# Mixing 16 images in one matmul on half the array, and what moves behind it

## The chip, the core and the metric

The kernel runs on one core of a Trainium2 chip. The metric is the device time in microseconds of one execution. The kernel before takes 2175.64 us in the median of 3 runs (2174.15 to 2178.89). The profile is of one execution of 2174.5 us, in which the time from the first to the last instruction (the span) is 2172.7 us. TensorE's engine is called PE in the profile, and its weight loads PEld; VectorE is DVE, ScalarE is ACT, GpSimd is POOL, and SP issues the DMAs.

## The reference

A layer of a Fourier neural operator, on 16 images of 256 x 256 points and 64 channels in float32:

```python
kernel = kernel_real + 1j * kernel_imag                     # (20, 20, 64, 64)
fft = jnp.fft.rfftn(points, axes=(1, 2))                    # points: (16, 256, 256, 64)
idx1 = jnp.concatenate([jnp.arange(H - M1 // 2, H), jnp.arange(0, M1 // 2)])
modes = fft[:, idx1, :M2, :]                                # 20 x 20 low modes
modes = jnp.einsum('xyij,bxyj->bxyi', kernel, modes)
spec = jnp.zeros((B, H, Wr, C), dtype=fft.dtype)
spec = spec.at[:, idx1, :M2, :].set(modes)
ifft = jnp.fft.irfftn(spec, s=(H, W), axes=(1, 2))
return ifft + points @ w_lin.T + points
```

Each of the 20 x 20 kept modes has a complex 64 x 64 matrix of its own, by which the 64 channels of all 16 images are multiplied.

## The kernel before

The work has three stages, one after the other. The forward stage (0 to 662 us) reads all images once and makes their low modes by matmuls with tables of cosines and sines; it runs with the loads. The mixing stage (662 to 759 us), which the change touches, multiplies the modes. The inverse stage (759 us to the end) reads the images again, adds the linear part and stores the result.

The mixing stage goes over 20 half-rows of modes, q = 0 to 19; an even q is a positive frequency ("plus", buffer 0), an odd q a negative one ("minus", buffer 1). For each q:

- SP loads 20 complex 64 x 64 matrices, 640 KB, into kbuf; `turn_kernels` (L367) turns them on PE in ten transposes of 128 x 128 into three banks, and ACT and DVE copy these out (L183) into lbuf.
- `mix` (L442) multiplies. For each of 20 kx the stationary operand is the 128 x 64 matrix (real and imaginary rows together). The moving operand is 16 columns of mstat, the real and the imaginary part of 8 images; two matmuls, one for each half of the images, go to the two halves of the array (tile positions 0 and 64) and so to two halves of a bank's partitions. Each float32 matmul is two records in the trace: 40 matmuls are 80 records.
- ACT copies the plus result out (`take_plus`, L597).

For each pair k of half-rows, `combine` (DVE, L675 to L677) adds and subtracts plus and minus, from 128 partitions (2 halves of the images x 64 channels) into yrow, which holds a cosine row and a sine row. `spread` (PE, L455) turns yrow, for each row in four transposes of 128 x 104 into a bank of its own; ACT copies row 0 and DVE row 1 into spec (L189).

The order is written out by hand. PE's `step(k)` is: turn 2k+1, mix 2k, turn 2k+2, spread(k) with both rows, mix 2k+1. Both mixes of a step wait for combine(k) (`ysum_in`), since they overwrite what it reads. Each engine works through its own queue in order; on DVE a step is combine(k), two copies of turned kernels, `take_spread(k)` for row 1. Steps 2 to 8 are a loop.

Of the kernel before, what the change touches and what calls it, by code (L numbers as in the profile page):

```python
# [28 lines left out]
F32 = mybir.dt.float32  # L29
ALU = mybir.AluOpType  # L30

P = 128
H = W = 256
C = 64
KX = 20
KP = 11
ROWS = 2 * KP - 1
# [11 lines left out]
HALF = 64  # L49
CLASS = 32  # L50
MODES = 2 * KX
# [16 lines left out]
def spectral_conv(nc, x, k_re, k_im, w_lin, t_h, t_w, t_id, t_iw, t_ih, out):  # L68
    NB = x.shape[0]
    BH = NB // 2  # L70
    with ExitStack() as ctx:
# [29 lines left out]
        kbuf = [stage_two(2 * KN) for _ in range(2)]  # L101
        lbuf = [stage_two(KX * C) for _ in range(2)]
        mstat = [stage_two(MW) for _ in range(2)]
        yrow = stage_two(2 * BH * HALF)
        yplus = stage_two(KX * NB)

        held = sb("held", [P, 2 * KP * MW], F32)
        modes = held[:]
# [3 lines left out]
        hrow = spec[:, 0:16 * W]  # L112
        hcol = spec[:, 16 * W:16 * W + 2 * ROWS * C]

        xt = sb("xt", [P, 4, UNIT], F32)
        copies = sb("copies", [PAIR, 2, HALF], F32)
        rows_now = sb("rows_now", [P, 2, UNIT], F32)
# [58 lines left out]
            src = bank[2 + j % 4][:].rearrange("p (q g m) -> p q g m", q=4, g=4)[:, :, :, 0:ROWS]  # L176
            return copy(sub(hcol, wh * ROWS * C + 4 * (j % 4), [[1, 4], [16, 4], [C, ROWS]]), src)  # L177

        K_BANKS, MIX_BANKS, S_BANKS = (0, 1, 2), (3, 4), (5, 6)

        def put_kernels(copy, j, buf):
            n = min(UNIT, KX * C - UNIT * j)
# [2 lines left out]
        def put_spread(copy, c, row):  # L185

            ky = (0, 10)[c] if isinstance(c, int) and c < 2 else c - 1
            src = bank[S_BANKS[row]][0:PAIR, :].rearrange("p (i e c) -> p i e c", e=2, c=C)
            return copy(sub(spec[0:PAIR, :], (ky + 10 * row) * C,  # L189
                            [[ROWS * C, BH // 2], [BH // 2 * ROWS * C, 2], [1, C]]), src)  # L190

        def put_modes(copy, b, part):

# [91 lines left out]
        @block.gpsimd  # L285
        def _(pool):
            pool.memset(w_nat[:], 0.0).then_inc(w_zeroed, 1)
            pool.memset(copies[:], 0.0)
            pool.memset(credit[:, 0:1], 0.0).then_inc(now_used, 3)
            for s in range(SLOTS_3):  # L290
                pool.memset(credit[:, 3 + s:4 + s], 0.0).then_inc(stored[s], 16)
            pool.wait_ge(h_done, NB * (TILES // 2))
            pool.memset(yrow, 0.0).then_inc(zeroed, 1)
            pool.wait_ge(modes_in, 2 * NB)

            def stationary(q, buf, at):

                wait(pool, mix_done, q - 1)
                pool.tensor_copy(mstat[buf], modes[:, bass.ds(at * MW, MW)]).then_inc(mstat_in, 1)

            stationary(0, 0, 0)
            stationary(1, 1, KP + 10)
            with pool.Fori(1, 10) as k:
                stationary(2 * k, 0, k)
                stationary(2 * k + 1, 1, k + KP)

            pool.wait_ge(s_act, KP)
            pool.wait_ge(s_dve, KP - 1)

            def copy_group(n, v, image, odd, after):  # L310

                if not (isinstance(n, int) and n < 2):
                    pool.wait_ge(iw_done, n - 1)
                for r in range(2):
                    src = sub(spec[HALF * odd:HALF * odd + MODES, :], image * (ROWS * C) + 4 * v + 2 * r,
                              [[1, 2], [C, ROWS]])
                    dst = sub(copies[HALF * r:HALF * r + MODES, :, :], v % 2 * HALF, [[CLASS, 2], [1, ROWS]])
                    pool.wait_ge(*(after if r == 0 else (copies_in, 2 * n + 1)))
                    pool.tensor_copy(dst, src).then_inc(copies_in, 1)  # L319

            def rows_of(m, wq, par):

                pool.wait_ge(now_used, 2 * m + 1)
                pool.wait_ge(copies_in, 2 * GROUPS + 4 * m)
                pool.nop(nofuse=True)
                src = sub(rows_all[0:ROWSPEC, :], par * WCLASS * C + wq * UW, [[WCLASS, C], [1, UW]])
                dst = sub(rows_now[0:ROWSPEC, :, :], wq % 2 * UNIT, [[UW, C], [1, UW]])
                pool.tensor_copy(dst, src).then_inc(now_in, 1)  # L328

            def inverse(b, par, image, last=False):  # L330

                pool.wait_ge(b_in, (b + 1) * GROUPS)
                for wq in range(TILES // 2):
                    m = b * (TILES // 2) + wq
                    rows_of(m, wq, par)
                    if last:
                        if wq == 0:
                            pool.memset(credit[:, 1:2], 0.0).then_inc(copies_in, 2 * GROUPS)
                        continue
                    for v in range(2 * wq, 2 * wq + 2):  # L340
                        n = (b + 1) * GROUPS + v
                        copy_group(n, v, image, 1 - par, (now_in, m + 1) if v % 2 == 0 else (copies_in, 2 * n))

            for n in range(GROUPS):
                copy_group(n, n, 0, 0, (copies_in, 2 * n) if n else (mstat_in, 2 * (KP - 1)))
            with pool.Fori(0, BH - 1) as i:
                inverse(2 * i, 0, i)
                inverse(2 * i + 1, 1, i + 1)
            inverse(NB - 2, 0, BH - 1)
            inverse(NB - 1, 1, None, last=True)  # L350
# [3 lines left out]
        def _(pe):  # L354
# [77 lines left out]
            def mix(q, c):  # L432

                q, buf = q
                pe.wait_ge(kt_act, 2 * q + 2)
                pe.wait_ge(kt_dve, q + 1)
                pe.wait_ge(mstat_in, q + 1)
                if c is not None:
                    pe.wait_ge(ysum_in, c + 1)
                for kx in range(KX):  # L440
                    for half in range(2):
                        last = pe.matmul(bank[MIX_BANKS[buf]][half * C:(half + 1) * C, kx * NB:(kx + 1) * NB],  # L442
                                         lbuf[buf][:, kx * C:(kx + 1) * C],
                                         sub(mstat[buf], kx * 2 * NB + half * BH, [[NB, 2], [1, BH]]),
                                         start=True, stop=True, tile_position=(0, half * C))
                last.then_inc(mix_done, 1)

            def spread(c):

                pe.wait_ge(ysum_in, c + 1)  # L450
                for row in range(1 if isinstance(c, int) and c == 0 else 2):
                    wait(pe, (s_act, s_dve)[row], c - row)
                    for i in range(BH // 2):
                        at = (row * BH + 2 * i) * HALF
                        last = pe.transpose(bank[S_BANKS[row]][0:PAIR, i * P:(i + 1) * P],  # L455
                                            yrow[:, at:at + PAIR], ident[:])
                    last.then_inc(s_done, 1)

            def step(k):
                turn_kernels((2 * k + 1, 1), k + 1)  # L460
                mix((2 * k, 0), k)
                if not (isinstance(k, int) and k == 9):
                    turn_kernels((2 * k + 2, 0), k + 2)
                spread(k)
                mix((2 * k + 1, 1), k)

            mix((0, 0), None)
            turn_kernels((2, 0), 2)
            mix((1, 1), None)
            pe.wait_ge(zeroed, 1)  # L470
            spread(0)
            pe.wait_ge(w_ready, 1)
            pe.wait_ge(inv_in, 2 * 16)
            step(1)
            with pe.Fori(2, 9) as k:
                step(k)
            step(9)
            spread(10)


            def turn_x(Q, t, half):
# [78 lines left out]
        def _(act):  # L560
# [33 lines left out]

            def take_plus(k):
                act.wait_ge(mix_done, 2 * k + 1)
                act.copy(yplus, bank[MIX_BANKS[0]][:, 0:KX * NB]).then_inc(plus_in, 1)  # L597

            def step(k):
                kernels(2 * k + 1, 1)  # L600
# [28 lines left out]
        def _(dve):  # L629
# [19 lines left out]
            def combine(c):  # L649


                wait(dve, s_done, 2 * c - 1)
                minus = bank[MIX_BANKS[1]][:]
                cos_row = sub(yrow, 0, [[HALF, BH], [1, MODES]])
                sin_re, sin_im = (sub(yrow, BH * HALF + ri, [[HALF, BH], [2, KX]]) for ri in range(2))

                def both(y):
                    return sub(y, 0, [[1, BH], [BH, MODES]])

                def one(y, ri):  # L660
                    return sub(y, ri * BH, [[1, BH], [NB, KX]])

                if isinstance(c, int) and c == 0:
                    dve.wait_ge(mix_done, 1)
                    dve.wait_ge(zeroed, 1)
                    dve.tensor_copy(cos_row, both(bank[MIX_BANKS[0]][:])).then_inc(ysum_in, 1)
                elif isinstance(c, int) and c == 1:
                    dve.wait_ge(mix_done, 2)
                    dve.tensor_copy(cos_row, both(minus))
                    dve.tensor_scalar(sin_im, one(minus, 0), -1.0, None, ALU.mult)  # L670
                    dve.tensor_copy(sin_re, one(minus, 1)).then_inc(ysum_in, 1)
                else:
                    dve.wait_ge(plus_in, c - 1)
                    dve.wait_ge(mix_done, 2 * c)
                    dve.tensor_tensor(cos_row, both(yplus), both(minus), ALU.add)  # L675
                    dve.tensor_tensor(sin_im, one(yplus, 0), one(minus, 0), ALU.subtract)
                    dve.tensor_tensor(sin_re, one(minus, 1), one(yplus, 1), ALU.subtract).then_inc(ysum_in, 1)  # L677

# [95 lines left out]
```

## Time and profile before

| | |
|---|---|
| median of 3 runs | 2175.64 us |
| profiled execution | 2174.5 us, span 2172.7 us |
| mean granted clock of PE | 0.957 of 2.4 GHz |
| busy over the span | PE 1932.2, PEld 1395.2, DVE 694.8, ACT 898.6, POOL 223.5 us |
| mixing stage | 662.28 us (first mix) to 759.00 us (first copy of the inverse) |

Busy time counts from a record's start to its end. Matmuls are pipelined, so one record of 200 ns does not mean that a record is finished every 200 ns; the rate is read from a piece of the chain, its time over its count of records. In a row of the chain the three entries are the start, the time that the piece adds to the chain, and what it is. The granted clock is given as a share: 1.00 is 2.4 GHz, 0.50 is 1.2 GHz. A wait for several semaphores is put down to the one whose engine was last seen at work, which need not be the right one.

### The profile page before, as it was taken

What the parts mean: (1) busy time and instruction counts of PE and PEld (TensorE: products, weight loads), DVE (VectorE), ACT (ScalarE), POOL (GpSimd) and SP (SyncE); (2) the same over time, 40 slices, a digit from 0 to 9 for tenths busy, and PEclk for the clock granted to TensorE, in tenths of its full rate; (3) what the DMA queues carried; (4) which work ended last, traced back from release to release, by engine and by line L of the source; (5) the groups of instructions that cost most, each with busy time, mean ns of one, the idle gap of its engine ahead of it and who ended that gap; (6) DMA issues with size and microseconds to landing.
All of it is one profiled execution on the core that took longest, in us unless ns stands there. A gap on an engine that the chain in (4) does not pass through costs nothing.

```text
span 2172.7 us, 129253 instructions
## 1 busy us (share of the span) xinstructions
PE 1932.2 (89%) x56797; PEld 1395.2 (64%) x56797; DVE 694.8 (32%) x1200; ACT 898.6 (41%) x1566; POOL 223.5 (10%) x673
## 2 busy tenths in 40 slices
PE   4767767667669989999999999999999999999998
PEld 1433323324338867777777777777777777777777
DVE  0101001001012334444444444444444444444444
ACT  1333323323332224444444444444444444444444
POOL 0000000000001121111111111111111111111100
PEclk7989899988988979999999999999999999999999
DMA  9999999999995749999999999999999999999998
GB/s 397 421 422 422 422 422 422 422 422 422 422 364 111 186 181 384 387 388 390 386 387 388 388 389 388 388 390 389 387 390 388 389 389 387 388 388 387 389 387 317
DMA packets 163314, 819.57 MB, mean 377 GB/s; under 512 B 64493, under 2 KB 64853, under 8 KB 64981
## 3 DMA queue, kind: packets, MB, share of 16 engines
q1 hardware_dynamic: 163285, 819.16, 96.6%
q8 instruction: 21, 0.34, 0.1%
q14 instruction: 8, 0.07, 0.0%
HBM read 550.67 MB, written 268.44 MB: 377 GB/s over the span
## 4 chain that ended last, share of the span: by engine, by line
PE 78%; DMA 17%; issue 2%; ACT 1%; SPq 1%; POOL 0%; DVE 0%; ACTq 0%; DVEq 0%; POOLq 0%
PE banks L526 24%; PE banks L485 23%; DMA ring<-in_x 17%; PE banks L512 12%; PE banks L382 6%; PE banks L493 5%; PE banks L442 3%; PE banks L417 2%; PE banks L398 2%; PE banks L367 1%; SPq L208 1%; PE banks L455 1%; ACT spec L570 0%; ACT held L198 0%; POOL copies L319 0%
## 5 line engine op out<-in xcount | busy, mean ns | idle before, releaser
L526 PE MATMUL banks<-w_two,xt 64*64 64x64 f32 x32768 | 540.2, 220 | 1.2 <-issue 1.2
L617 ACT COPY xt<-banks 128x512 f32<-128x512 f32 x1024 | 526.3, 599 | 30.5 <-PE banks L485 30.5
L526 PEld LDWEIGHTS banks<-w_two,xt 64*64 64x64 f32 x32768 | 504.7, 135 | 27.3 <-issue 1.7
L485 PE MATMUL banks<-ident,ring 128*128 128x128 f32 x4096 | 506.4, 277 | 9.3 <-issue 2.8
L164 DVE COPY ring<-banks 128x512 f32<-128x512 f32 x768 | 483.2, 685 | 82.7 <-PE banks L526 75.0
L485 PEld LDWEIGHTS banks<-ident,ring 128*128 128x128 f32 x4096 | 445.8, 141 | 30.9 <-issue 17.1
L382 PE MATMUL banks<-ring,dft_h 128*32 128x512 f32 x2048 | 286.7, 694 | 193.2 <-DMA ring<-in_x 157.6
L164 ACT COPY ring<-banks 128x512 f32<-128x512 f32 x256 | 150.2, 587 | 707.7 <-PE banks L526 707.7
L710 DVE COPY held<-banks 117x256 f32 (+1 forms) x272 | 115.6, 425 | 727.9 <-PE banks L493 727.9
L382 PEld LDWEIGHTS banks<-ring,dft_h 128*32 128x32 f32 x2048 | 63.8, 119 | 385.4 <-issue 298.6
L512 PE MATMUL banks<-rows_now,inv_h 21*64 21x512 f32 x4096 | 287.2, 614 | 1.6 <-issue 1.6
L570 ACT COPY spec<-banks 128x512 f32<-128x512 f32 x128 | 132.9, 1038 | 349.3 <-PE banks L382 349.3
L319 POOL COPY copies<-spec 40x42 f32 (+1 forms) x512 | 129.1, 252 | 951.1 <-PE banks L493 896.3
L493 PEld LDWEIGHTS banks<-inv_w,copies 40*21 40x21 f32 x8704 | 77.6, 98 | 217.5 <-issue 211.6
L177 DVE COPY spec<-banks 128x336 f32<-128x336 f32 x64 | 47.6, 744 | 442.8 <-PE banks L398 437.6
L493 PE MATMUL banks<-inv_w,copies 40*21 40x64 f32 x8704 | 125.4, 225 | 4.7 <-POOL copies L319 2.2
L328 POOL COPY rows_now<-held 117x512 f32<-117x512 f32 x128 | 78.2, 611 | 237.0 <-DVE held L710 163.2
L417 PEld LDWEIGHTS banks<-dft_w,spec 128*64 128x64 f32 x2688 | 93.9, 137 | 12.7 <-issue 12.7
L417 PE MATMUL banks<-dft_w,spec 128*64 128x80 f32 x2688 | 96.5, 233 | 0.0
L512 PEld LDWEIGHTS banks<-rows_now,inv_h 21*64 21x64 f32 x4096 | 59.8, 130 | 45.6 <-issue 45.6
L398 PEld LDWEIGHTS banks<-ident,spec 128*128 128x128 f32 x512 | 61.5, 151 | 40.1 <-ACT spec L570 40.1
L398 PE MATMUL banks<-ident,spec 128*128 128x128 f32 x512 | 65.3, 291 | 18.1 <-ACT spec L570 18.1
(38 smaller groups left out, 347.7 us busy)
## 6 DMA issues: line engine op xcount, KB each, us to landing
ring<-in_x SPq DMA_DIRECT2D x512, 1024.0 KB, 9.2
out_y<-ring SPq DMA_DIRECT2D x256, 1024.0 KB, 7.0
ring<-in_k_re SPq DMA_DIRECT2D x20, 320.0 KB, 3.5
ring<-in_k_im SPq DMA_DIRECT2D x20, 320.0 KB, 4.2
dft_w<-in_t_w SPq DMA_DIRECT2D x1, 320.0 KB, 18.6
inv_h<-in_t_ih SPq DMA_DIRECT2D x1, 128.0 KB
inv_w<-in_t_iw SPq DMA_DIRECT2D x1, 104.0 KB
ident<-in_t_id SPq DMA_DIRECT2D x1, 64.0 KB, 18.4
```

What stands on the lines that cost most here:

```text
L164: return copy(dst, sub(bank[4 + 2 * s + r][:], 0, [[1, UW], [UW, C]]))
L319: pool.tensor_copy(dst, src).then_inc(copies_in, 1)
L382: last = pe.matmul(bank[t % 2][32 * g:32 * g + 32, :], dft_h[:, hh, :], tile[:, :, 16 * g:16 * g + 16], start=hh == 0, stop=hh == 1, tile_ ...
L398: last = pe.transpose(bank[2 + j % 4][:, P * q:P * (q + 1)], hrow[:, c16 * W + wh * P:c16 * W + (wh + 1) * P], ident[:])
L417: last = pe.matmul(bank[6 + k // 6][half * C:(half + 1) * C, at:at + 2 * MODES], hcol[:, (wh * ROWS + m) * C:(wh * ROWS + m + 1) * C], dft ...
L485: last = pe.transpose(bank[half][:, P * q:P * (q + 1)], ring[:, at:at + P], ident[:])
L493: last = pe.matmul(bank[first_bank + r][CLASS * g:CLASS * g + ROWS, cc * WCLASS:(cc + 1) * WCLASS], copies[HALF * r:HALF * r + MODES, v % ...
L512: last = pe.matmul(bank[4 + g][half * C:(half + 1) * C, :], inv_h[rows, hh, half * C:(half + 1) * C], rows_now[rows, par, :], start=True, ...
L526: last = pe.matmul(o, xt[rows, 2 * s + q // 4, at:at + C], w_two[rows, :], start=False, stop=q == UW - 1, skip_group_check=True, tile_posi ...
L570: act.copy(sub(hrow, t * TILE_W, [[1, TILE_W], [W, 16]]), bank[t % 2][:].rearrange("p (w c) -> p w c", c=16)).then_inc(h_evac, 1)
L617: act.copy(xt[:, half, :], bank[half][:]).then_inc(xt_in, 1)
L710: dve.tensor_copy(dst, src).then_inc(b_in, 1)
```

## The change

The mix takes all 16 images in one matmul: 32 moving columns, 20 matmuls in place of 40, all on the first half of the array. Its result lies on 64 partitions and is 640 columns long, so each of the two results takes two banks (4 and 5, 6 and 7). Combine and `take_plus` work on 64 partitions with operands of twice the length. yrow lies on 64 partitions in a buffer of its own. Each row is turned in eight transposes of 64 x 104 in place of four of 128 x 104. There is one bank left for both rows of the spread (bank 3): row 0 is turned where the spread stood, row 1 after the second mix of the step, once ACT has copied row 0 out.

```diff
-        K_BANKS, MIX_BANKS, S_BANKS = (0, 1, 2), (3, 4), (5, 6)
+        K_BANKS, S_BANK = (0, 1, 2), 3
+        mix_out = [pairs[2 + buf][0:C, 0:MW] for buf in range(2)]
...
                 for kx in range(KX):
-                    for half in range(2):
-                        last = pe.matmul(bank[MIX_BANKS[buf]][half * C:(half + 1) * C, kx * NB:(kx + 1) * NB],
-                                         lbuf[buf][:, kx * C:(kx + 1) * C],
-                                         sub(mstat[buf], kx * 2 * NB + half * BH, [[NB, 2], [1, BH]]),
-                                         start=True, stop=True, tile_position=(0, half * C))
+                    last = pe.matmul(mix_out[buf][:, kx * 2 * NB:(kx + 1) * 2 * NB], lbuf[buf][:, kx * C:(kx + 1) * C],
+                                     mstat[buf][:, kx * 2 * NB:(kx + 1) * 2 * NB], start=True, stop=True)
                 last.then_inc(mix_done, 1)
...
+            def spread(c, row):
+
+                if row == 0:
+                    pe.wait_ge(ysum_in, c + 1)
+                    pe.nop(nofuse=True)
+                    wait(pe, s_dve, c - 1)
+                else:
+                    pe.wait_ge(s_act, c + 1)
+                pe.nop(nofuse=True)
+                for i in range(BH):
+                    at = (row * NB + 2 * i) * HALF
+                    last = pe.transpose(bank[S_BANK][0:PAIR, i * C:(i + 1) * C], yrow[:, at:at + PAIR], ident[0:C, 0:C])
+                last.then_inc(s_done, 1)
...
                 if not (isinstance(k, int) and k == 9):
                     turn_kernels((2 * k + 2, 0), k + 2)
-                spread(k)
+                spread(k, 0)
                 mix((2 * k + 1, 1), k)
+                spread(k, 1)
...
-                wait(dve, s_done, 2 * c - 1)
...
                     dve.wait_ge(plus_in, c - 1)
                     dve.wait_ge(mix_done, 2 * c)
+                    dve.wait_ge(s_done, 2 * c - 2)
                     dve.tensor_tensor(cos_row, both(yplus), both(minus), ALU.add)
+                    dve.wait_ge(s_done, 2 * c - 1)
                     dve.tensor_tensor(sin_im, one(yplus, 0), one(minus, 0), ALU.subtract)
                     dve.tensor_tensor(sin_re, one(minus, 1), one(yplus, 1), ALU.subtract).then_inc(ysum_in, 1)
```

PE's queue, the end of a step in the loop of the kernel before: the spread (L455) with row 0 and row 1, and behind it the second mix (L442).

```order
L455 MATMUL banks<-ident,ring 104x128 [waits s_act,ysum_in]
L455 MATMUL banks<-ident,ring 104x128 x3
L60 REGISTER_ALU
L455 MATMUL banks<-ident,ring 104x128 [waits s_dve]
L455 MATMUL banks<-ident,ring 104x128 x3
L435 REGISTER_ALU
L442 MATMUL banks<-ring 64x16 [waits mstat_in,ysum_in,kt_dve,kt_act]
L442 MATMUL banks<-ring 64x16 x39
L475 REGISTER_ALU
L475 COMPARE_AND_BRANCH
```

The same place of the changed kernel, where the spread's transposes are L457.

```order
L60 REGISTER_ALU [waits ysum_in]
L457 MATMUL banks<-ident,yrow 104x64 [waits s_dve]
L457 MATMUL banks<-ident,yrow 104x64 x7
L437 REGISTER_ALU
L442 MATMUL banks<-ring 64x32 [waits mstat_in,ysum_in,kt_dve,kt_act]
L442 MATMUL banks<-ring 64x32 x19
L457 MATMUL banks<-ident,yrow 104x64 [waits s_act]
L457 MATMUL banks<-ident,yrow 104x64 x7
L477 REGISTER_ALU
L477 COMPARE_AND_BRANCH
```

Row 1's transposes have moved behind the second mix, to the end of the step.

DVE's queue, a step in the loop of the kernel before: combine (L675 to L677), two copies of turned kernels (L183), row 1's copy out (L189).

```order
L673 REGISTER_ALU [waits s_done]
L675 TENSOR_TENSOR ring<-ring,banks 128x8x40 [waits mix_done,plus_in]
L676 TENSOR_TENSOR ring<-ring,banks 128x8x20
L677 TENSOR_TENSOR ring<-banks,ring 128x8x20
L632 ISA [waits mix_done]
L183 COPY ring<-banks 128x512 [waits kt_group]
L189 ISA [waits s_done]
L189 COPY spec<-banks 104x4x2x64
```

The same step of the changed kernel, where combine is L679 to L682 and row 1's copy out L191.

```order
L677 REGISTER_ALU [waits plus_in]
L678 REGISTER_ALU [waits mix_done]
L679 TENSOR_TENSOR yrow<-ring,banks 64x16x40 [waits s_done]
L680 REGISTER_ALU
L681 TENSOR_TENSOR yrow<-ring,banks 64x16x20 [waits s_done]
L682 TENSOR_TENSOR yrow<-banks,ring 64x16x20
L635 ISA [waits mix_done]
L185 COPY ring<-banks 128x512 [waits kt_group]
L191 ISA [waits s_done]
L191 COPY spec<-banks 104x8x64
```

DVE's order is the same, and its shapes are twice as long on half the partitions; the copy that ends a step waits for transposes that PE now issues after the second mix, and the next combine stands behind that copy.

## Rows read from the trace of the kernel before

**Rows 1.** The page: busy time of the engines; shares of the last chain.

```profile
PE 1932.2 (89%) x56797; PEld 1395.2 (64%) x56797; DVE 694.8 (32%) x1200; ACT 898.6 (41%) x1566; POOL 223.5 (10%) x673
...
PE 78%; DMA 17%; issue 2%; ACT 1%; SPq 1%; POOL 0%; DVE 0%; ACTq 0%; DVEq 0%; POOLq 0%
```

**Rows 2.** Stretches: length, busy time (records) by engine, granted clock, DMA share, GB/s.

```profile
663.40:673.60 10.20, 10.20 (x144) 9.78 (x142) 1.18 (x2) 0.96 (x2) 1.45 (x2) 0.50 0.32 67
...
680.50:683.90 3.40, 3.40 (x18) 3.19 (x16) 0.69 (x1) 1.61 (x4) 0.51 (x1) 0.50 0.07 18
683.90:755.60 71.70, 68.00 (x1576) 64.24 (x1574) 27.25 (x48) 22.50 (x47) 10.86 (x15) 1.00 0.76 187
755.60:759.00 3.40, 1.08 (x8) 0.83 (x8) 2.07 (x4) 0.59 (x1) 0.00 (x1) 1.00 0.00 0
```

**Rows 3.** The chain in order of time, at 1.2 GHz: mix, turn, spread.

```profile
675.71 4.39 PE banks L442 x80
680.10 2.33 PE banks L367 x10
682.42 1.65 PE banks L455 x8
```

**Rows 4.** The chain at 2.4 GHz: one step of the loop and the next one's first mix.

```profile
688.20 2.51 PE banks L442 x80
690.71 1.24 PE banks L367 x10
691.95 0.87 PE banks L455 x8
692.83 2.44 PE banks L442 x80
695.27 1.25 PE banks L367 x10
...
696.55 0.38 ACT ring L183
...
696.95 2.51 PE banks L442 x80
```

**Rows 5.** All engines in order of time: start, length, engine, line, shapes, [idle before].

```profile
692.75 2.41 PEld L442 LDWEIGHTS banks<-ring 128*64 128x64 f32 x80 [0.18 <-issue]
693.00 0.69 DVE L189 COPY spec<-banks 104x512 f32 x1 [0.53 <-PE banks L455]
...
695.39 0.75 DVE L675 TENSOR_TENSOR ring<-ring,banks 128x320 f32<-128x320 f32 x1 [1.70 <-PE banks L442]
...
695.89 1.03 ACT L183 COPY ring<-banks 128x512 f32<-128x512 f32 x2 [2.78 <-PE banks L367]
...
696.40 0.40 DVE L677 TENSOR_TENSOR ring<-banks,ring 128x160 f32<-128x160 f32 x1
...
696.91 2.44 PEld L442 LDWEIGHTS banks<-ring 128*64 128x64 f32 x80 [0.65 <-ACT ring L183]
```

**Rows 6.** The chain in the inverse stage: 64 x 64 matmuls on four quarters.

```profile
804.72 2.03 PE banks L526 x128
```

**Rows 7.** Groups by line and shape, 688.15 to 749.45 us: combine (busy, mean ns).

```profile
L675 DVE TENSOR_TENSOR ring<-ring,banks 128x320 f32<-128x320 f32 x7 | 5.3, 758 | 12.0 <-PE banks L442 12.0
...
L676 DVE TENSOR_TENSOR ring<-ring,banks 128x160 f32<-128x160 f32 x7 | 3.0, 422 | 0.0
```

**Rows 8.** The chain at the end of the stage: last step, combine, last spread.

```profile
749.51 2.51 PE banks L442 x80
...
755.62 0.73 DVE ring L675
756.35 0.33 DVE ring L676
...
757.05 1.10 PE banks L455 x8
758.17 0.70 DVE spec L189
```

More of the change, by code:

```diff
@@ L103, in spectral_conv @@
         mstat = [stage_two(MW) for _ in range(2)]
-        yrow = stage_two(2 * BH * HALF)
-        yplus = stage_two(KX * NB)
+        yplus = stage_two(MW)[0:C, :]
         held = sb("held", [P, 2 * KP * MW], F32)
@@ L113, in spectral_conv @@
         hcol = spec[:, 16 * W:16 * W + 2 * ROWS * C]
+        yrow_both = sb("yrow", [C, 2 * NB * HALF], F32)
+        yrow = yrow_both[:]
         xt = sb("xt", [P, 4, UNIT], F32)
@@ L187, in put_spread @@
             ky = (0, 10)[c] if isinstance(c, int) and c < 2 else c - 1
-            src = bank[S_BANKS[row]][0:PAIR, :].rearrange("p (i e c) -> p i e c", e=2, c=C)
-            return copy(sub(spec[0:PAIR, :], (ky + 10 * row) * C,
-                            [[ROWS * C, BH // 2], [BH // 2 * ROWS * C, 2], [1, C]]), src)
+            src = bank[S_BANK][0:PAIR, :].rearrange("p (i c) -> p i c", c=C)
+            return copy(sub(spec[0:PAIR, :], (ky + 10 * row) * C, [[ROWS * C, BH], [1, C]]), src)
         def put_modes(copy, b, part):
@@ L292, in _ @@
             pool.wait_ge(h_done, NB * (TILES // 2))
-            pool.memset(yrow, 0.0).then_inc(zeroed, 1)
+            pool.memset(yrow_both[:], 0.0).then_inc(zeroed, 1)
             pool.wait_ge(modes_in, 2 * NB)
@@ L440, in mix @@
                 for kx in range(KX):
-                    for half in range(2):
-                        last = pe.matmul(bank[MIX_BANKS[buf]][half * C:(half + 1) * C, kx * NB:(kx + 1) * NB],
-                                         lbuf[buf][:, kx * C:(kx + 1) * C],
-                                         sub(mstat[buf], kx * 2 * NB + half * BH, [[NB, 2], [1, BH]]),
-                                         start=True, stop=True, tile_position=(0, half * C))
-                last.then_inc(mix_done, 1)
[L448 to L457, printed above, removed]
+                    last = pe.matmul(mix_out[buf][:, kx * 2 * NB:(kx + 1) * 2 * NB], lbuf[buf][:, kx * C:(kx + 1) * C],
+                                     mstat[buf][:, kx * 2 * NB:(kx + 1) * 2 * NB], start=True, stop=True)
+                last.then_inc(mix_done, 1)
+            def spread(c, row):
[10 more added lines that the diff above has]
+                last.then_inc(s_done, 1)
             def step(k):
@@ L463, in step @@
                     turn_kernels((2 * k + 2, 0), k + 2)
-                spread(k)
+                spread(k, 0)
                 mix((2 * k + 1, 1), k)
+                spread(k, 1)
             mix((0, 0), None)
             turn_kernels((2, 0), 2)
+            pe.wait_ge(w_ready, 1)
             mix((1, 1), None)
             pe.wait_ge(zeroed, 1)
-            spread(0)
-            pe.wait_ge(w_ready, 1)
+            spread(0, 0)
             pe.wait_ge(inv_in, 2 * 16)
@@ L477, in _ @@
             step(9)
-            spread(10)
+            spread(10, 0)
+            spread(10, 1)
             def turn_x(Q, t, half):
@@ L596, in take_plus @@
                 act.wait_ge(mix_done, 2 * k + 1)
-                act.copy(yplus, bank[MIX_BANKS[0]][:, 0:KX * NB]).then_inc(plus_in, 1)
+                act.copy(yplus, mix_out[0]).then_inc(plus_in, 1)
             def step(k):
@@ L649, in combine @@
             def combine(c):
-                wait(dve, s_done, 2 * c - 1)
-                minus = bank[MIX_BANKS[1]][:]
-                cos_row = sub(yrow, 0, [[HALF, BH], [1, MODES]])
-                sin_re, sin_im = (sub(yrow, BH * HALF + ri, [[HALF, BH], [2, KX]]) for ri in range(2))
+                minus = mix_out[1]
+                cos_row = sub(yrow, 0, [[HALF, NB], [1, MODES]])
+                sin_re, sin_im = (sub(yrow, NB * HALF + ri, [[HALF, NB], [2, KX]]) for ri in range(2))
                 def both(y):
-                    return sub(y, 0, [[1, BH], [BH, MODES]])
+                    return sub(y, 0, [[1, NB], [NB, MODES]])
                 def one(y, ri):
-                    return sub(y, ri * BH, [[1, BH], [NB, KX]])
+                    return sub(y, ri * NB, [[1, NB], [2 * NB, KX]])
                 if isinstance(c, int) and c == 0:
@@ L665, in combine @@
                     dve.wait_ge(zeroed, 1)
-                    dve.tensor_copy(cos_row, both(bank[MIX_BANKS[0]][:])).then_inc(ysum_in, 1)
+                    dve.tensor_copy(cos_row, both(mix_out[0])).then_inc(ysum_in, 1)
                 elif isinstance(c, int) and c == 1:
                     dve.wait_ge(mix_done, 2)
+                    dve.wait_ge(s_done, 1)
                     dve.tensor_copy(cos_row, both(minus))
```

## The prediction

> **What bounds the kernel now.** The page comes first: PE is busy 89% of the span and 78% of the chain that ended last runs over it, DMA 17% [rows 1]. That is a mean over stages, and the change touches one: the mixing, from 662 to 759 us. So the second view is the table of stretches around it [rows 2]. From 683.9 to 755.6 us PE has work in 68.0 of 71.7 us while VectorE has it in 27.3; what a change here is worth is read from PE's own order and from the one gap in it. The same rows tell of the clock: 1.2 GHz from 663.4 to 683.9 us, although PE hardly paused, 2.4 GHz from there on, and 1.2 GHz again after 755.6 to 759.0 us, in which PE worked 1.08 us of 3.40 around a chain of VectorE.
>
> Third, the chain in order of time. A step of the loop in the middle of the stage reads: mix 2.51, turn 1.24, spread 0.87, mix 2.44, turn 1.25, then 0.4 in which PE stands [rows 4]. The step's first mix starts at 688.20 and the next step's at 696.95: 8.75 us. The standing piece is put down to ScalarE, L183, but that copy ends at 695.89 + 1.03 = 696.92, after the next weight load has started at 696.91; VectorE's combine, L675 to L677, ended at 696.40 + 0.40 = 696.80 [rows 5]. So the edge that matters is mix, then combine (695.39 to 696.80, 1.41 us), then the next mix, with 1.25 us of turning laid over it. The second copy out of the spread's banks, L189 on VectorE at 693.00, lies under a running mix and costs nothing today.
>
> **The change part by part.** All sums are made against the profiled execution, 2174.5 us around a span of 2172.7; the median shown, 2175.6, is 1.1 above it.
>
> *Mix.* 80 records (two for each of 40 matmuls) become 40, each with 32 moving columns in place of 16, all on one half of the array. What a record costs on a half alone the trace doesn't show, so it is bounded. Now 80 records take 2.44 us [rows 4], 30.5 ns each; the halves alternate, so each half takes one every 61 ns. L526 works on four quarters with the same 64-column load and 64 moving columns: 128 records in 2.03 us [rows 6], 15.9 ns each, and every quarter takes one each 63 ns. Two tiles or four, 16 columns or 64: the beat of one tile stays at 61 to 63. So the value I take is 40 x 61 = 2.44 us, no gain. Lower end: each record has its own price, 40 x 30.5 = 1.22 us. Upper end: load and columns in turn. Transposes take 109 ns each for 128 moving columns (0.87 over 8, rows 4), that is 0.85 ns a column, so 61 + 27 = 88 ns and 3.5 us.
>
> The Trainium skill speaks for the lower end: "TensorEngine Tiling (Array Packing)", section Instruction Overhead, gives a matmul a fixed overhead, with one column as dear as 60, and advises against taking a tiling factor from a dimension that is already small. By that alone the halved count would halve the mix; the two tile patterns above speak against it, and it stands below as a rival.
>
> *Spread.* 8 transposes with 128 moving columns become 16 with 64. Half of 109 ns each if columns set it (the loads of 128 and 104 columns in the turn and the spread take the same 109 to 124 ns), 109 if not: 0.44 to 0.87 us a row. I take 0.44 (two rows together 0.87, as now). But row 1 now stands behind the second mix, so PE changes its form of work twice more in a step. From spread to mix the weight loads stand 0.18 us today [rows 5]; for the two new changes I put 0.3, as an estimate.
>
> *Combine.* The same 16 images lie on 64 partitions, so every operand is twice as long: 640, 320, 320 elements in place of 320, 160, 160. L675 takes 758 ns and L676 422 [rows 7]: 336 ns for 160 elements, so 640 cost 758 + 2 x 336 = 1430 and 320 cost 758. The three follow each other with the overlap of now (0.73, 0.33 and 0.33 again on the chain, rows 8): 1.39 becomes 2 x 1.39 = 2.8 us. ScalarE's copy of the plus half (L597) doubles too; it lies under turn and mix as now, and no chain of the stage runs over it.
>
> *What the order does to it.* VectorE's queue is in order: row 1's copy out (0.70 us, rows 8) stands ahead of the next combine. Before, row 1 was turned before the second mix, so this copy was over when that mix ended. Now row 1 is turned after the second mix, and behind the mix come, in a row: row 1's transposes (0.44 + 0.2 tail, the tail from 1.10 for 8 at the end against 0.87 in the loop, rows 4 and 8), the copy 0.70, combine 2.8, 0.1 to the next load. That is 4.2 us from one mix to the next, under which PE has only row 1 itself and one turn of 1.25. The next mix, the next mode's kernels and, through mix_done and kt_group, POOL's and SP's feeds all queue behind this wait; they have slack (POOL 10.9 us of 71.7, DMA 0.76, rows 2). The waits on s_act and s_dve that share the one bank end early: those copies have a whole mix of time.
>
> Step at 2.4 GHz: 2.44 + 1.25 + 0.44 + 2.44 + 0.64 + 0.70 + 2.8 + 0.1 + 0.3 = 11.1 against 8.75, so 2.35 more. Seven such steps lie between 688.20 and 749.51 [rows 4, 8]: 16.5. The entry into them adds the new serial piece once, about 2. The end (749.51 to 758.87 now, 9.36) becomes 2.5 + 0.5 + 2.5 + 0.75 + 0.7 + 2.9 + 0.85 (row 0) + 0.7 (its copy, which row 1 waits for) + 0.85 + 0.7 = 12.95: 3.6. Together about 22 us.
>
> *The clock.* In that step, behind row 1's last transpose, 0.2 + 0.70 + 2.8 + 0.1 = 3.8 us pass, of which the turn and its change of form fill 1.4: PE stands 2.4 us, seven times. Now it stands 0.4. The stretch from 755.6 to 759.0 has just this shape, a wait for combine, a few transposes, a wait for a copy, and behind it the clock was 1.2 GHz; and from 663.4 us on an unbroken PE (10.20 of 10.20 us to 673.6, and on to 680.5) stayed at 1.2 GHz until a stretch of nothing but transposes (x18, 680.5 to 683.9), a turn followed by a spread of 1.65 us, had run [rows 2, 3]. After the change the transposes of a row are half as wide and PE has idle time in each step. So I expect the clock to fall within a few steps and to be 1.2 GHz for about two thirds of the stage, an estimate between the half and the whole.
>
> The Trainium skill puts the same danger as a rule of loop nests, "TensorE: Matmul & The Clock Gate", section Loop structure matters more than you think: a matmul burst between waits runs cold. The trace agrees at 759 us; by the rule alone the stage would be cold throughout, the rival below.
>
> A step at 1.2 GHz: two mixes of 4.39, a turn of 2.33, rows of 0.83 (half of 1.65) and 0.83 + 0.3 [rows 3], and VectorE's 0.70 + 2.8 + 0.1 which the PE clock doesn't touch, and 0.3: 17.0. Seven steps cost 7 x 8.25 = 58 more than now. The entry (682.42 + 1.65 = 684.07 to 688.20 now) becomes 4.39 + 1.13 + 0.7 + 2.9 = 9.1, less the 0.8 that the spread before it loses: 4 more. The end, by the same list with mixes of 4.39 and rows of 0.83 and 1.13, some 18.5 against 9.4: 9 more. That makes 71 us. Two thirds of the way from 22 to 71 is 55: 2174.5 + 55 = 2229.5 for a profiled execution, 2230 to 2231 for a median, about 2.5% slower. All that follows the stage is shifted as it is: the first copies of the inverse wait for the last spread, and PE is cold there already.
>
> **Rivals.**
> The clock holds 2.4 GHz from 684 us as now: only the new wait counts, 2175.6 + 22 = 2198. For it: 70 us of mixing ran at 2.4 GHz with a gap of 0.4 in each step. Against it: the gap grows to 2.4.
> The clock stays at 1.2 GHz to the end of the stage: 2175.6 + 71 = 2247. For it: the 20 us of full work without a rise; against it: turn and row stand together twice a step, and such a run brought the rise.
> Not slower: a record costs its own 30 ns and no more on one half. Then each step loses 2 x 1.22 from 11.1 and lands at 8.7, as now; entry and end leave 1 to 2 us: 2177, if the clock holds. It decides where a mix takes under 1.25 us. For it only the skill's rule; against it the beat of 61 and 63 ns.
> Dearer terms (load and columns in turn, 3.5 us a mix, and a cold clock): past 2256.
>
> **How the numbers follow.** Forecast (part of the stage at 1.2 GHz, 2208 to 2244) 0.55; cold throughout 0.22; clock held 0.13; not slower 0.06, of which a third lies below; dearer 0.04. About 0.2%, 4.4 us, is what a measurement of this kernel can tell from no change. Faster by more 0.03, within 0.05, slower 0.92. The range reaches from the held clock, 2196, to just past the cold stage, 2256; outside are the 0.06, the 0.04 and some of the edges.
>
> **What would show it.** A mix of 40 records at 2.4 to 2.5 us in the chain (1.2 would make the rival right); combine's three at 1.43, 0.76, 0.76; row 1's copy directly ahead of combine on VectorE, released by the row's transposes; PE's wait before the even mix 2 us or more; the granted clock at 0.5 in much of 690 to 810 us. If combine is near its old length, or VectorE takes the copy before the second mix ends, the stall is wrong; if the clock is 1.0 in all of it, 2198 is the answer.

## The result, and the profile after

The changed kernel takes 2220.41 us in the median (2219.41 to 2221.78, 4 runs) against 2176.16 us for the kernel before: 1.0227 times as long, 95% interval 1.0206 to 1.0248. The profiled execution has a span of 2219.1 us, 46.4 more than before, and a mean granted clock of 0.944 against 0.957.

The mixing stage holds nearly all of it. From the first mix to the first copy of the inverse it takes 142.6 us (660.90 to 803.46) in place of 96.7; the inverse stage takes 1415.6 us in place of 1413.7, and the mixing starts 1.4 us earlier.

First the stretches of the kernel after, to be held against [rows 2] (length, busy time by engine, granted clock, DMA share, GB/s):

```profile
662.40:689.70 27.30, 27.30 (x201) 25.26 (x200) 6.75 (x10) 5.32 (x10) 2.88 (x4) 0.50 0.35 74
...
696.50:703.30 6.80, 4.70 (x65) 4.34 (x65) 3.49 (x5) 1.54 (x3) 0.72 (x1) 1.00 0.62 132
703.30:710.20 6.90, 6.90 (x56) 6.50 (x54) 0.83 (x2) 1.64 (x3) 0.72 (x1) 0.51 0.30 60
...
717.00:785.30 68.30, 58.04 (x579) 54.08 (x577) 21.14 (x31) 15.93 (x30) 7.21 (x10) 0.75 0.56 145
785.30:803.40 18.10, 13.02 (x112) 12.22 (x112) 4.35 (x7) 1.85 (x3) 0.00 (x0) 0.50 0.00 1
```

The clock no longer rises once and stays. It falls behind a stretch in which PE stood for about 2 of 6.8 us, rises again behind one in which it didn't stand, and does so in each of the six steps from 702.98 us on: the mean of 717.0 to 785.3 us is 0.75, half of the time at each level. The end of the stage is at 1.2 GHz throughout.

One step of the loop, from the chain in order of time, answering to [rows 4]:

```profile
702.98 4.16 PE banks L442 x40
707.14 2.33 PE banks L368 x10
709.46 0.93 PE banks L457 x8
710.39 2.45 PE banks L442 x40
712.84 0.60 PE banks L457 x8
...
716.02 0.60 DVE yrow L682
716.62 0.14 issue
716.76 4.25 PE banks L442 x40
```

A step takes 13.78 us (702.98 to 716.76) in place of 8.75. The even mix and the turn behind it run at 1.2 GHz (4.2 and 2.33 us, as in [rows 3]), the odd mix at 2.4 GHz takes 2.45 us. Between row 1's transposes and the next even mix the chain leaves PE. What is there shows in the timeline of all engines (start, length, engine, line, shapes, idle before), answering to [rows 5]:

```profile
713.59 0.69 DVE L191 COPY spec<-banks 104x512 f32 x1 [3.83 <-PE banks L457]
...
714.20 1.22 DVE L679 TENSOR_TENSOR yrow<-ring,banks 64x640 f32<-64x640 f32 x1
...
715.34 0.68 DVE L681 TENSOR_TENSOR yrow<-ring,banks 64x320 f32<-64x320 f32 x1
715.94 0.67 DVE L682 TENSOR_TENSOR yrow<-banks,ring 64x320 f32<-64x320 f32 x1
...
716.76 4.25 PE L442 MATMUL banks<-ring 128*64 128x32 f32 x40 [2.09 <-DVE yrow L682]
```

VectorE waits 3.83 us for row 1's transposes, copies row 1 out, and only then starts combine. PE stands 2.09 us for combine's last part; the release is named rightly this time.

Where the 46.4 us are: from the first mix to the start of the loop's first step 29.9 against 25.9 us, 4 more; seven steps 94.8 (690.75 to 785.50) against 61.3, 33.4 more; the end 18.0 against 9.5, 8.5 more; the rest 0.5. The 4 us of the entry are no firm part of the change. The first stretch at 1.2 GHz ends at 683.9 us in the profile before and at 689.7 in this one, but at 667.5 in the run with the short fill (below), whose code is the same up to the loop.

### The profile page after: what moved, and what is told of

The parts are those of the page before. It is cut to its first block, busy times and chain, and to the rows that moved or that the text cites. A ratio compares the mean times of both kernels' runs of the same rounds, so it can differ in the third digit from the quotient of the medians.

```text
span 2219.1 us, 127847 instructions
## 1 busy us (share of the span) xinstructions
PE 1964.9 (89%) x56081; PEld 1424.2 (64%) x56081; DVE 704.0 (32%) x1200; ACT 900.7 (41%) x1566; POOL 223.1 (10%) x673
## 4 chain that ended last, share of the span: by engine, by line
PE 77%; DMA 17%; issue 3%; DVE 1%; ACT 1%; SPq 1%; POOL 0%; DVEq 0%; ACTq 0%; POOLq 0%
PE banks L529 23%; PE banks L488 22%; DMA ring<-in_x 17%; PE banks L515 12%; PE banks L383 6%; PE banks L496 5%; PE banks L442 3%; PE banks L418 2%; PE banks L399 2%; PE banks L368 1%; PE banks L457 1%; SPq L209 1%; ACT spec L573 0%; DVE yrow L681 0%; DVE yrow L682 0%
## 5 line engine op out<-in xcount | busy, mean ns | idle before, releaser
L442 PE MATMUL banks<-ring 128*64 128x32 f32 x800 | 71.8, 262 | 16.2 <-DVE yrow L682 15.7
```

Of the source, the lines that this page charges most:

```text
L442: last = pe.matmul(mix_out[buf][:, kx * 2 * NB:(kx + 1) * 2 * NB], lbuf[buf][:, kx * C:(kx + 1) * C], mstat[buf][:, kx * 2 * NB:(kx + 1) * ...
```

## The experiments

The theory: VectorE's order (row 1's copy ahead of combine) and combine's doubled length make a wait of 2 us for PE in each step, the mix itself is no faster, and because PE stands, the clock falls. The rivals: the wait alone costs the 44 us; one of the two parts makes the whole wait; the mix on one half costs time by itself; the moving columns count.

**The wait filled, in long code.** Output that nobody reads, behind each odd turn:

```diff
                 turn_kernels((2 * k + 1, 1), k + 1)
+                for _ in range(17):
+                    pe.transpose(pairs[2][:, 768:896], ident[:], ident[:])
                 mix((2 * k, 0), k)
```

> The changed kernel, with 17 transposes of the identity (109 ns each at 2.4 GHz, 1.85 us) put on PE behind each odd turn, where PE now stands 2.1 us before the even mix; their output is read by nobody. Theory (a new wait, and because PE stands in it the clock falls for half of each step): the fill lies under the wait, the clock stays at 2.4 GHz after the first rise, the even mix takes 2.45 instead of 4.45 us and the turn behind it 1.25 instead of 2.33, a step falls from 13.77 to about 10.7 us, and the time to about 2195 us. Rival (the clock is no matter of the wait, the loss is the wait alone): the clock alternates as before and the time is 2220 us or, where the fill sticks out at 1.2 GHz (3.7 us), up to 2235.

Measured: 2716.05 us (2708.91 to 2731.27), 1.252 times the kernel before. As a time this is a miss of 520 us. In the mixing stage the forecast came true: the first copy of the inverse is at 772.9 us in place of 803.5, and a step takes 10.77 us. The loss lies in the inverse stage, whose code is unchanged. It became an experiment of its own (below).

**The wait filled, in short code.** Two matmuls of 512 columns, in the loop's steps alone:

```diff
+                for _ in range(0 if isinstance(k, int) else 2):
+                    pe.matmul(bank[5][:], ident[:], held[:, 0:UNIT], start=True, stop=True)
```

> The fill again with less code: in the loop's steps alone (2 to 8), PE does two matmuls of 512 moving columns behind the odd turn, whose output nobody reads; 8 more instructions in place of 102. In the run with 17 transposes the mixing stage had become 30.5 us shorter (first copy of the inverse at 772.9 against 803.5 us) and the clock had stayed at 2.4 GHz, but the inverse stage had become 500 us longer, with 254 packets in the instruction queue against 19 and PE idle for no release in each pass of its loop. Theory: the loss there was code that has to be fetched in each pass; with the short fill the queue shows about 20 packets again, the mixing loop's step is 10.8 us at 2.4 GHz, and the time is 2195 us (2188 to 2204). Rival (work in the gap by itself disturbs the inverse): far above 2220 again.

Measured: 2192.68 us (2192.11 to 2200.82) beside 2171.48, ratio 1.012 (1.009 to 1.015). The chain of one step, and a stretch that holds the whole loop:

```profile
683.30 2.49 PE banks L442 x40
685.79 1.24 PE banks L368 x10
687.04 0.58 PE banks L457 x8
687.62 2.45 PE banks L442 x40
690.07 0.60 PE banks L457 x8
...
694.03 0.97 PE banks L442 x14
```

```profile
667.50:759.70 92.20, 86.63 (x1040) 73.91 (x1040) 37.64 (x53) 26.68 (x52) 12.26 (x17) 1.00 0.66 160
759.70:775.00 15.30, 10.39 (x90) 9.55 (x89) 3.69 (x5) 1.86 (x3) 0.00 (x0) 0.50 0.01 3
```

With PE at work in the wait the clock is 1.00 over 92 us and a step takes 10.73 us (683.30 to 694.03); behind the loop, where there is no fill, it is 0.50 again. The chain still runs from row 1 over its copy and combine to the even mix, before which PE stands 0.41 us behind the fill, so this is the price of the wait alone: 10.73 - 8.75 = 2.0 us a step. The other 2.8 us of the changed kernel's 13.54 (94.75 over 7) are the clock. Over the seven steps that is 14 us and 20 us. The rival "the wait alone" falls: doing more work on PE made the kernel 1% faster. That total says more than the fill did: the seven steps are 20 us shorter, but the entry too is 9 us shorter (20.9 against 29.9), because the clock rose earlier, before any fill. In the long-code run, which fills step 9 as well, the end takes 13.2 us, against 18.0 in the changed kernel and 9.5 in the kernel before: of the end's 8.5 us some 4.8 go with the clock.

**Row 1's copy on ScalarE.** The same copy, issued by the other engine; VectorE's `take_spread` is left out:

```diff
+            def take_row1(c):
+                act.wait_ge(s_done, 2 * c + 1)
+                put_spread(act.copy, c, 1).then_inc(s_dve, 1)
...
                 take_spread(k)
+                take_row1(k)
```

> The changed kernel, with row 1's copy out of the spread's bank moved from VectorE to ScalarE, so that combine doesn't stand behind it. Theory: the chain from the odd mix to the even one loses row 1's transposes, the copy and two releases, about 1.2 us of 4.0, and PE's wait shrinks from 2.1 to 0.9 us. If the clock then holds 2.4 GHz, a step takes about 9.5 us and the kernel about 2185; if it still alternates, a step takes about 12.6 and the kernel about 2210. Rival (combine's doubled length alone makes the wait): no change, 2220.

Measured: 2188.69 us (2181.64 to 2192.91) beside 2173.12, ratio 1.0083 (1.0057 to 1.0108). In the chain two even mixes stand 9.55 us apart:

```profile
672.21 2.49 PE banks L442 x40
...
681.02 0.61 DVE yrow L688
681.62 0.14 issue
681.76 2.49 PE banks L442 x40
```

PE's wait is down to 1.0 us, and the mixes run at 2.4 GHz. Most of the loss is back (a ratio of 1.0083 in place of 1.0227) by moving one copy that has nothing to do with the mix.

**Combine for half the images.** The modes of the other half are left out:

```diff
-                cos_row = sub(yrow, 0, [[HALF, NB], [1, MODES]])
+                cos_row = sub(yrow, 0, [[HALF, BH], [1, MODES]])
...
-                    return sub(y, 0, [[1, NB], [NB, MODES]])
+                    return sub(y, 0, [[1, BH], [NB, MODES]])
```

> The changed kernel, with combine done for 8 of the 16 images only (operands of 320, 160 and 160 elements as in the kernel before); the modes of the other 8 images are left out of yrow. Theory: combine takes 1.4 instead of 2.4 us, PE's wait shrinks from 2.1 to 1.1 us; with the clock held a step takes about 9.7 us and the kernel about 2187, with the clock alternating 12.8 and 2212. Rival (the wait is row 1's copy, not combine's length): 2220.

Measured: 2191.42 us (2186.45 to 2192.89) beside 2173.12, ratio 1.0084 (1.0059 to 1.011); even mixes 9.61 us apart. So neither part makes the whole wait: without either one the step is 9.6 us, with both 10.73, each at 2.4 GHz.

**Both remedies.**

> The changed kernel with both remedies at once: row 1's copy on ScalarE and combine for 8 of the 16 images only (the modes of the other 8 images are left out). By themselves they brought the loop's step to 9.55 and 9.61 us at 2.4 GHz, against 10.72 with the wait filled. Theory (one chain, its pieces add): the chain from the odd mix to the even one is shorter than row 1 and the turn but for some 0.1 to 0.3 us, a step takes about 8.6 to 8.8 us as in the kernel before, and the time is 2174 us (2168 to 2182), no slower than before. Rival (the mix on one half, or row 1 itself, costs time beside the wait): 2184 us or more.

The edit is the sum of the two before. Measured: 2169.57 us (2167.25 to 2181.45) beside 2171.03, ratio 1.0005 (0.9986 to 1.0024). From one odd mix to the next:

```profile
693.53 2.45 PE banks L442 x40
695.98 0.58 PE banks L457 x8
696.56 1.24 PE banks L368 x10
697.80 2.45 PE banks L442 x40
700.25 1.24 PE banks L368 x10
701.49 0.58 PE banks L457 x8
702.07 2.45 PE banks L442 x40
```

No wait is left in the chain, a step takes 8.54 us, and the kernel is level with the kernel before. The rival that the mix on one half costs time by itself falls: it takes 2.45 us here, and 2.44 to 2.51 before. The two rows do take 0.3 us a step more of PE (1.16 against 0.87), but the 0.4 us in which PE stood before are gone.

**The order alone, in the kernel before.** Row 1 turned behind the second mix, everything else as before:

```diff
-                spread(k)
+                spread(k, (0,))
                 mix((2 * k + 1, 1), k)
+                spread(k, (1,))
```

> The kernel before, with one part of the change alone: row 1 is turned behind the second mix of the step instead of ahead of it. Mix on both halves, combine on 128 partitions and two spread banks stay. Theory: row 1's transposes and its copy out now stand ahead of combine, PE waits about 1.1 us more in each step; clock held: a step of 9.75 us and about 2185 us in all; clock falling as in the changed kernel: about 2206. Rival (the copy still ends in time, the order costs nothing): 2176.

Measured: 2189.82 us (2181.15 to 2191.15) beside 2173.12, ratio 1.0084 (1.0061 to 1.0106); even mixes 9.50 us apart in the chain (684.42 to 693.92), with row 1's copy ahead of combine in it. The order by itself is worth 0.75 us a step at 2.4 GHz, without any change of the mix. In all three kernels with a wait of about 1 us the clock fell two or three times in the loop, not in each step: its mean over the seven steps is 0.93 to 0.95, against 0.76 with the wait of 2.09 us and 1.00 with none. None of these runs, nor the one with both remedies, gives PE other work in the wait, so a shorter wait by itself keeps the clock up, without the columns that the fill added.

**Half the moving columns.**

```diff
-                    last = pe.matmul(mix_out[buf][:, kx * 2 * NB:(kx + 1) * 2 * NB], ...
+                    at, n = kx * 2 * NB, 2 * NB if c is None else NB
+                    last = pe.matmul(mix_out[buf][:, at:at + n], lbuf[buf][:, kx * C:(kx + 1) * C],
```

> The changed kernel with 16 moving columns in place of 32 in every mix but the first of each buffer; the other 16 columns keep old values, so most modes are not computed. Theory (a mix on one half of the array is paced by its 40 loads of 64 columns): a mix takes 2.45 us at 2.4 GHz and 4.4 at 1.2, as with 32 columns, and the time stays at 2220 (2212 to 2225). Rival (moving columns count): a mix takes 1.2 to 1.6 us, and the time falls below 2205.

Measured: 2236.57 us (2227.36 to 2240.18) beside 2171.48, ratio 1.0296 (1.0261 to 1.0331). The mixes are where they were expected, once at each level of the clock:

```profile
744.21 4.42 PE banks L443 x40
...
751.98 2.44 PE banks L443 x40
```

```profile
666.60:751.90 85.30, 81.19 (x605) 75.56 (x603) 21.94 (x31) 16.91 (x32) 7.93 (x11) 0.50 0.37 78
```

16 columns take as long as 32, so the loads pace a mix, not its columns. But the time wasn't 2220: the clock stayed at 1.2 GHz for 85 us without a break, and the median is 16 us longer. The run so happens to come near the prediction's rival "cold throughout": about 65 us over its kernel before, and a cold step of 16.53 us (711.15 to 727.68), where 17.0 were put. PE had work in 81.19 of the 85.30 us, so a busy PE does not by itself bring the clock back; what does is not shown.

**The 20 matrices shared out over the halves.** The change's idea without its cost: 32 columns and 20 matmuls, but even and odd kx on different halves, so that the result keeps 128 partitions.

```diff
-                    for half in range(2):
-                        last = pe.matmul(bank[MIX_BANKS[buf]][half * C:(half + 1) * C, kx * NB:(kx + 1) * NB],
...
+                    par, at = kx % 2, kx // 2 * 2 * NB
+                    last = pe.matmul(bank[MIX_BANKS[buf]][par * C:(par + 1) * C, at:at + 2 * NB],
+                                     lbuf[buf][:, kx * C:(kx + 1) * C],
+                                     mstat[buf][:, kx * 2 * NB:(kx + 1) * 2 * NB],
+                                     start=True, stop=True, tile_position=(0, par * C))
```

The spread becomes 32 matmuls a row with an identity of 64, on four places of the array, and the modes' order in the tables of the inverse follows.

> The kernel before with another split of the mix: all 16 images in one matmul of 32 columns, as in the change, but the 20 kx alternate between the two halves of the array, so that each half loads 10 matrices in place of 20 and combine stays on 128 partitions. A row is turned by 32 small matmuls (64 rows, 32 loaded columns) on four places of the array in place of 4 transposes; the spread stays where the kernel before has it. Theory (each half takes one 64-column load every 58 to 61 ns, the halves work side by side): a mix takes 1.2 to 1.3 us, a row about 1.0 us, a step 7.3 us against 8.75, and the time is about 2163 us if the clock holds. Rival (the two halves load in turn, 30 ns each): also 1.2 us for 40 records, so this run doesn't tell these two apart, but with 16 columns on one half it would be 1.2 as well, which the run beside it shows. Rival (small matmuls are dearer, 30 ns a record): rows of 1.9 us, a step of 9 us, 2178 us.

Measured: 2164.53 us (2158.94 to 2171.64, 10 runs) beside 2171.48 (13 runs), ratio 0.997 (0.9955 to 0.9985): 0.3% less, the one version here that beats both kernels. A step in the chain, and the two places where PE stopped:

```profile
700.64 1.35 PE banks L441 x40
701.99 1.24 PE banks L366 x10
703.23 1.92 PE banks L457 x128
705.15 1.29 PE banks L441 x40
706.44 1.26 PE banks L366 x10
...
707.72 0.38 ACT ring L183
...
708.11 1.36 PE banks L441 x40
...
741.56 3.27 issue
```

A mix of 40 records takes 1.3 us on two halves, against 2.45 on one, and with 16 columns on one half it is still 2.44: two halves do load side by side, and 30 ns is not the price of a record. A step is 7.47 us (700.64 to 708.11), 1.3 less than before. In this execution, the longest of the ten (2171.64 us), some of the gain is lost: PE stopped for 2.74 us at 684.38 and for 3.27 us at 741.56 with no release in the trace, and the clock fell behind both. Why it stopped stays open.

**The code ahead of the loop.** For the 500 us of the first fill:

```diff
+            for _ in range(51):
+                pe.transpose(bank[5][:, 256:384], ident[:], ident[:])
             mix((0, 0), None)
```

> The changed kernel with 51 transposes of the identity put in a straight line ahead of the first mix, outside of the loop of the mixing stage; as many more instructions as in the run with 17 transposes in three places, but none in the wait. Theory (the place of the inverse stage's loop in PE's code decides whether it is fetched again in each pass): the inverse stage is again some 500 us longer, the instruction queue shows about 250 packets, and the time is about 2700 us. Rival (the transposes in the wait did it): about 20 packets and 2215 to 2230 us, 6 to 11 us of it the 51 transposes themselves.

Measured, in a single run: 2744.03 us. The instruction queue, and PE's weight loads of the inverse stage, in this kernel:

```profile
q8 instruction: 245, 4.01, 0.7%
```

```profile
L490 PEld LDWEIGHTS banks<-ident,ring 128*128 128x128 f32 x4096 | 526.9, 158 | 266.5 <-issue 252.2
```

and in the changed kernel itself:

```profile
q8 instruction: 19, 0.31, 0.1%
...
L488 PEld LDWEIGHTS banks<-ident,ring 128*128 128x128 f32 x4096 | 446.8, 141 | 34.1 <-issue 20.4
```

The 51 transposes stand outside the loop and far ahead of the inverse stage, and the loss is the same as with 51 in the waits: from its first copy on, the inverse takes 1939 us here and 1938 there, against 1416 in the changed kernel. So it comes from the code that stands ahead of it, not from what PE does in the gap. That the inverse's code is fetched again in each pass is argued from the count of packets and not shown, and which length of code makes the difference is open (8 more instructions did nothing, 102 did).

The run tells something of the clock as well, as its loop is that of the changed kernel. It enters the loop at 2.4 GHz and falls in the first step all the same. Its seven steps take 99.8 us in place of 94.75, one of them a cold one of 16.56 (701.50 to 718.06). How much of the loop is cold is therefore not fixed by the loop's code.

## Why the prediction held, and where its terms were off

The forecast was 2230 us with 2196 to 2256 around it; 2220.41 is 44 us over the kernel before, 55 were forecast.

*Mix.* 40 records on one half were put at 2.44 us; they take 2.45. The beat of a tile, read from two halves and four quarters [rows 4, 6], held, and the rival by the fixed price of a record is out: 40 records on one half 2.45 us, on two halves 1.3, with half the columns 2.44. The Trainium skill, "TensorEngine Tiling (Array Packing)", section Instruction Overhead, makes one column as dear as 60, and the trace agrees as far as it goes: 16 or 32 took the same. It also advises against taking a tiling factor from a dimension that is already small. The prediction read this as speaking for a shorter mix. But the change gives up the factor, and its mix is no shorter; where the factor was taken from the 20 matrices and the columns stayed at 32, as the advice would have it, the mix took 1.3 us.

*Spread.* A row of 8 transposes was put at 0.44 in the loop and takes 0.58 to 0.60 with its change of form, which stood apart in the sum (0.3 for two); the two rows of a step, 1.18 us with it, came out as put.

*Combine.* This term was mis-sized: 2.8 us forecast, 2.42 measured (714.20 to 716.62). The slope of 336 ns for 160 elements came from two different instructions [rows 7]. The same instruction with half the images and with all gives less: the first of combine 682 ns for 320 elements and 1223 for 640, the second 411 for 160 and 676 for 320, so 265 to 270 for 160.

*The wait.* Its place and its order came out as written: row 1's transposes, the copy, combine, mix. PE stands 2.09 us, 2.4 were forecast; combine's error of 0.4 covers the difference. The step at 2.4 GHz is 10.7, not 11.1 us. In the loop the ScalarE copy (426 ns, now 685) and the s_act and s_dve waits cost nothing, as forecast.

*The clock.* The fall and its cause were right. The runs with a filled, a shorter and no wait show the cause. The kernel before already had the clock down behind the wait for combine at the end of its stage [rows 2]:

```profile
759.00:772.60 13.60, 9.99 (x476) 6.47 (x480) 5.54 (x14) 0.00 (x0) 7.42 (x30) 0.50 0.02 4
```

The size was off. "Two thirds of the stage at 1.2 GHz" is near what the whole stage shows: its mean is 0.68, which makes 64% of the time. But the first 20 us of the stage are cold in both kernels, and the sum laid the two thirds over the difference to the kernel before, most of which is the seven steps. There it was about half (mean 0.76). The share was an estimate with no row behind it, and here the forecast had luck: with half the columns the clock stayed down, and the median was 2236.57. What brings the clock back was read wrongly or too narrowly: the prediction took a turn followed by a row for it, and with half the columns these follow each other in every step and the clock stayed at 1.2 GHz for 85 us.

The Trainium skill, "TensorE: Matmul & The Clock Gate", section Loop structure matters more than you think, calls a loop nest bad in which a long wait for a DMA stands between the matmuls, because PE then goes cold. The prediction applied that to any wait between bursts of matmuls. The trace agrees only in the direction: the loop's clock is 0.76 with a wait of 2.09 us, 0.93 to 0.95 with one of about 1 us, and 1.00 with the 0.4 us of the kernel before.

In sums: entry 4, steps 33.4, end 8.5, against 2 to 4, 16.5 to 58, and 3.6 to 9. The steps that failed are the two-thirds share, which was about half in the loop, and combine's length, 2.42 us in place of 2.8; both pointed the same way, to a longer time than the 44 us measured.

## What to carry to other kernels

Before a matmul is made wider, ask what paces it. Here it was the load of the 64 stationary columns, which each half of the array does by itself, so giving up a half to save instructions gains nothing, and sharing the loads out over both halves made the mix half as long. A copy that moves behind a later release blocks everything behind it on its engine; look at what stands next in that queue. And a wait on TensorE is paid twice when the clock falls with it: filling it with work that nobody needs is a cheap test of which part is which, if the code stays short and the steps are compared, not only the totals.

## What the runs showed of the hardware that was not expected

- 102 more instructions on PE ahead of the inverse stage, whether in the wait or outside of it, made that stage some 520 us longer (1938 and 1939 us in place of 1416), with 254 and 245 packets on the instruction queue in place of 19 and PE idle for no release; 8 more did not.
- The clock can lock to a loop: with a step of some 13.75 us it spent half of each step at either level, for six steps, so that the same mix took 4.16 to 4.45 us at one place and 2.45 at the other.
- With half the moving columns and the same loads and order the clock stayed at 1.2 GHz for 85 us in place of changing in each step, although PE had work in 81 of them; the median was 16 us longer.
- In two kernels whose code is the same up to the loop of the mixing stage, the clock rose at 667.5 us in one profile and at 689.7 in the other; the entry into the loop took 20.9 and 29.9 us.
